# Starting the feed-forward product inside attention's last quarter, with the first adapter folded into W1

### What does this kernel compute?

```python
# x: [8, 2048, 1024]
q = (x @ Wq.T).reshape(b, t, 8, 256)
kv_latent = x @ Wkv_down.T                              # 64 wide
k = (kv_latent @ Wk_up.T).reshape(b, t, 8, 256)
v = (kv_latent @ Wv_up.T).reshape(b, t, 8, 256)
attn = softmax(einsum('bqhd,bkhd->bhqk', q, k) / 16)
a = einsum('bhqk,bkhd->bqhd', attn, v).reshape(b, t, 2048) @ Wo.T
z = layernorm(x + a)
lt = z[:, 1:17]; even = lt[:, ::2]; odd = lt[:, 1::2]   # 8 tokens each
m1 = (even[:, :4, :, None] * odd[:, :4, None, :]).reshape(b, 4096, 1024)
m2 = (even[:, 4:, :, None] * odd[:, 4:, None, :]).reshape(b, 1024, 4096)
h = gelu(z @ W1.T + scale * einsum('bsd,bhd->bsh', z, m1) + b1)
out = h @ W2.T + scale * einsum('bsh,boh->bso', h, m2) + b2
return layernorm(z + out)
```

### What does the change do?

It does five things together.

- The split z (`zt`) lies over the queries' buffer `QS`; a head's part is free when its scores of the last quarter are done, and z tile c of the first block is loaded there during the last quarter and split.
- The first adapter is folded into each W1 tile ahead of its split: ScalarE makes the outer product in halves (`outer_w1`, eight 128x128 scalings a tile), VectorE adds it (`fold_w1`). `u4`, its spreading and `add_m1` go. W1 is loaded three tiles ahead, still into two buffers.
- Division by the row sums goes pair by pair of heads, over DRAM (`spread_r`) instead of by matmuls (`spread_rc`); the output map and statistics of the quarter before take slots spread over the quarter, and the norm partly in the next. Which engine makes eA is chosen by a running balance of the two.
- The last quarter's output map, statistics and norm run among F1 tiles 0 to 4.
- The W1 work of the last F1 tile of a group (`split_late`) moves among the F2 tiles that follow.

```diff
+def piece_slots(qi):
+    return [13 + i * (37 if qi == NQB - 1 else 48) // 32 for i in range(32)]
+def norm_slots(qi):
+    return [53 + k * 10 // 16 if qi == NQB - 1 else 64 + k * 12 // 16 for k in range(16)]
...
+ZLOAD = {max(8 * c + 10, 15): c for c in range(7)}
+ZSPLIT = {max(8 * c + 14, 19): c for c in range(7)}
...
 def scalar_makes_eA(u):
-    qi, r = divmod(u, 64)
-    if qi == 0:
-        return r % 5 in (1, 3)
-    return 4 <= r <= 13 or (16 <= r <= 30 and r % 2 == 0) or r == 48 or r >= 51
+    return EA_SHARE[u]
...
+def split_late(k):
+    return k % 4 == 3 and k % HCN > 3
+def late_step(m):
+    gg = m // DC
+    return HCN * (gg // NG) + 4 * (gg % NG + 1) + 3 if gg % NG < NG - 1 else None
...
# DMA queue
+        def load_z(tb, c):
+            if tb == 0:
+                e.wait_ge(pe_S, 64 * (NQB - 1) + 8 * (c + 1))
+                e.wait_ge(s_z1, 256)
+            elif c == 0:
+                e.wait_ge(pe_f1, HCN * tb)
+            e.dma_start(out=z_(c, 1).bitcast(F32),
+                        in_=z1d[c * 128:(c + 1) * 128, tb * TB:(tb + 1) * TB]).then_inc(s_zc[c], 16)
+        def load_w1(n):
+            if n < 2:
+                e.wait_ge(pe_S, NU - 8)
+            ge(e, v_w1, n - 1)
+            e.dma_start(out=w1f[:, (n % 2) * D:(n % 2 + 1) * D], in_=w1p[n % HCN]).then_inc(s_w1[n % 2], 16)
...
-                if k + 2 < NTB * HCN:
-                    load_w1(k + 2)
+                if k + 3 < NTB * HCN:
+                    load_w1(k + 3)
...
# TensorE
         weighted(NU - 1)
-        for lc in range(4):
-            spread_rc(NQB - 1, lc)
-        for d in range(DC):
-            y_map(NQB - 1, d, 0)
-            y_map(NQB - 1, d, 1)
-        for d in range(DC):
-            ln1_mean(NQB - 1, d)
-            ln1_sq(NQB - 1, d)
...
                 tb, hc = divmod(k, HCN)
-                s = k % 2
-                if hc == 0:
-                    u4(tb)
-                    if tb == 0:
-                        e.wait_ge(v_ev, 1)
+                if k == 2:
+                    for d in range(DC):
+                        y_map(NQB - 1, d, 0)
+                        y_map(NQB - 1, d, 1)
+                if k == 3:
+                    for d in range(DC):
+                        ln1_mean(NQB - 1, d)
+                        ln1_sq(NQB - 1, d)
...
# VectorE
+        def fold_w1(n, half):
+            ws = slice((n % 2) * D + half * 512, (n % 2) * D + (half + 1) * 512)
+            if half == 0:
+                e.wait_ge(s_w1[n % 2], 16 * (n // 2 + 1))
+            e.wait_ge(a_o1, 2 * n + half + 1)
+            e.tensor_add(w1f[:, ws], w1f[:, ws], w1t[:]).then_inc(v_w1f)
...
             if kind == "F1":
                 tb, hc = divmod(k, HCN)
-                add_m1(k)
-                if k + 2 < NTB * HCN:
+                if k == 1:
+                    residual(NQB - 1, 0)
+                split_h(k)
...
+                if k + 3 < NTB * HCN and not split_late(k):
+                    fold_w1(k + 3, 0)
+                if k + 2 < NTB * HCN and not split_late(k):
                     split_w1(k + 2)
-                split_h(k)
...
+                if k + 3 < NTB * HCN and not split_late(k):
+                    fold_w1(k + 3, 1)
...
-                j = k - (tb * NG + NG - 2) * DC
-                add_r2(k)
+                n = late_step(k)
+                if n is not None and k % DC == 1 and n + 2 < NTB * HCN:
+                    split_w1(n + 2)
+                if n is not None and k % DC in (3, 4) and n + 3 < NTB * HCN:
+                    fold_w1(n + 3, k % DC - 3)
...
# ScalarE
+        def outer_w1(n, half):
+            R, b = divmod(n, 8)
+            if n % 2 == 0 and half == 0:
+                e.wait_ge(s_ev1[b // 2], 16 * (R + 1))
+            ge(e, v_w1f, 2 * n + half)
+            for c in range(4):
+                o = (4 * half + c) * 16 + 2 * (R % 4) + 1
+                op = e.activation(out=w1t[:, c * 128:(c + 1) * 128], in_=evb1[:, b * 128:(b + 1) * 128],
+                                  func=AF.Copy, scale=z1cols[:, o:o + 1])
+            op.then_inc(a_o1)
...
         def gelu(n):
             hc = n % HCN
-            e.wait_ge(v_m1, n + 1)
+            e.wait_ge(pe_f1, n + 1)
```

More of the change, by code:

```diff
@@ L26 @@
 NU = NQB * H * KC // 2
+def piece_slots(qi):
+    return [13 + i * (37 if qi == NQB - 1 else 48) // 32 for i in range(32)]
+def norm_slots(qi):
+    return [53 + k * 10 // 16 if qi == NQB - 1 else 64 + k * 12 // 16 for k in range(16)]
+PIECE, PIECE_AT, NORM = {}, {}, {}
+for _qi in range(1, NQB):
+    for _i, _r in enumerate(piece_slots(_qi)):
+        PIECE[64 * _qi + _r] = _i
+        PIECE_AT[_qi, _i] = 64 * _qi + _r
+    for _k, _r in enumerate(norm_slots(_qi)):
+        NORM.setdefault(64 * _qi + _r, []).append((_qi - 1, _k))
@@ new lines @@
+SPLIT_AT = {}
+for _q in range(NQB - 1):
+    for _lc in range(4):
+        if _lc == 3:
+            SPLIT_AT[64 * _q + 75] = (_q, _lc)
+        elif _q == 0:
+            SPLIT_AT[64 + 3 + 2 * _lc] = (_q, _lc)
+        else:
+            SPLIT_AT[64 * _q + (38, 45, 59)[_lc]] = (_q, _lc)
+for _lc in range(3):
+    SPLIT_AT[64 * (NQB - 1) + (38, 45, 59)[_lc]] = (NQB - 1, _lc)
+BMAP = {3 + m * 57 // 32: m for m in range(32)}
+BTILE = {3 + (4 * i + 3) * 57 // 32 + 1: i for i in range(8)}
+WOLOAD = {3 + (2 * fc - fc % 4 - 4) * 57 // 32 + 1: fc for fc in range(4, 16)}
@@ new lines, with extra_work @@
+ZLOAD = {max(8 * c + 10, 15): c for c in range(7)}
+ZSPLIT = {max(8 * c + 14, 19): c for c in range(7)}
+def extra_work(u):
+    qi, r = divmod(u, 64)
+    act = vec = 0
+    if u >= 8 and r % 8 == 2:
+        act += 1
+    if u >= 16 and r % 16 == 9:
+        vec += 1
+    if u in SPLIT_AT:
+        act += 1
+        vec += 1
+    if qi == 0 and r in BTILE:
+        act += 1
+        vec += 1
+    vec += len(NORM.get(u, ()))
+    if qi == NQB - 1:
+        if r in ZSPLIT:
+            act += 1.7
+            vec += 1.8
+        if r in (8, 9):
+            vec += 1.8
+        if r in (60, 62):
+            act += 2.1
+        if r in (61, 62):
+            vec += 1
+    i = PIECE.get(u - 1)
+    if i is not None and i < 16 and i % 2 == 1:
+        vec += 1
+    i = PIECE.get(u + 2)
+    if i is not None and i >= 16 and i % 2 == 1:
+        act += 1
+    return act, vec
@@ L29, in scalar_makes_eA, with share_eA @@
+def share_eA():
+    out, lead = [], 0.0
+    for u in range(NU):
+        act, vec = extra_work(u)
+        lead += (1.12 + 0.62 * act) - (1.22 + 0.68 * vec)
+        mine = lead + 1.12 / 2 <= 0.74 / 2 + 0.0
+        lead += 1.12 if mine else -0.74
+        lead = max(-1.6, min(1.6, lead))
+        out.append(mine)
+    return out
+EA_SHARE = share_eA()
 def scalar_makes_eA(u):
-    qi, r = divmod(u, 64)
-    if qi == 0:
-        return r % 5 in (1, 3)
-    return 4 <= r <= 13 or (16 <= r <= 30 and r % 2 == 0) or r == 48 or r >= 51
+    return EA_SHARE[u]
@@ L191, in build_nc, with z_, h_, w1_ @@
     w2B = sb(es_ffn, "w2B", [128, 3 * 512], F32R, "right")
-    evb = sb(es_ffn, "evb", [128, 1024], F32, "right")
-    ubc = sb(es_ffn, "ubc", [128, TB], F32, "right")
-    hf = sb(es_ffn, "hf", [128, TB], F32, "right")
     sqf = sb(es_ffn, "sqf", [128, 2 * 512], F32, "right")
-    oddA = sb(es_ffn, "oddA", [128, DC * 4], F32R, "right")
-    oddB = sb(es_ffn, "oddB", [128, DC * 4], F32R, "right")
+    def z_(c, second):
+        return zt[:, (2 * c + second) * TB:(2 * c + second + 1) * TB]
+    def h_(slot, second):
+        o = 2 * (7 - slot) + second
+        return ht[:, o * TB:(o + 1) * TB]
+    def w1_(n, second):
+        s = 2 * (1 - n % 2) + second
+        return w1m[:, s * D:(s + 1) * D]
     def even_tmp(m):
@@ new lines, in move_u, with spread_r @@
+            e.dma_start(out=rsm[(h % 2) * 64:(h % 2) * 64 + 64, (P_ % 2) * 8:(P_ % 2 + 1) * 8],
+                        in_=us[64:65, :].rearrange("o (p c) -> o p c", c=8)).then_inc(s_ua[hq % 2], 16)
+        def spread_r(P_):
+            e.wait_ge(v_rc, P_ + 1)
+            e.dma_start(out=rsd[P_].rearrange("(p c) -> p c", c=8),
+                        in_=rsm[:, (P_ % 2) * 8:(P_ % 2 + 1) * 8]).then_inc(s_rd, 16)
+            e.wait_ge(s_rd, 16 * (P_ + 1))
+            ge(e, v_un, P_ - 1)
+            for par in range(2):
+                e.dma_start(out=rb[64 * par:64 * par + 64, (P_ % 2) * 512:(P_ % 2 + 1) * 512],
+                            in_=bass.AP(tensor=rsd.tensor, offset=rsd.offset + P_ * 1024 + par * 512,
+                                        ap=[[0, 64], [1, 512]])).then_inc(s_rb[P_ % 2], 16)
@@ new lines, in store_even, with load_even1 @@
+        def store_even():
+            e.wait_ge(v_ev, 4)
+            for i in range(4):
+                e.dma_start(out=evd.rearrange("r i o -> i r o")[i:i + 1],
+                            in_=sqs[8 + 2 * i:9 + 2 * i, :].rearrange("p (r o) -> p r o", r=4)).then_inc(s_evd, 16)
+            for i in range(4):
+                e.dma_start(out=ev1d[i:i + 1, :], in_=evb1[2 * i:2 * i + 1, :]).then_inc(s_evd, 16)
```

(229 more changed lines are left out.)

310 lines of the change are left out of this document (110 added, 200 removed).

### Where does the old version spend its time?

The page is one execution under the profiler, slowest core; times in us unless marked ns, Lnnn a source line. Parts: engine busy times, 40 slices in busy tenths (PEclk is TensorE's granted clock), DMA queues, the critical chain, the costliest instruction groups (busy, mean ns, idle before and its releaser), DMA issues.

```text
span 1875.2 us, 22409 instructions; the slowest of 8 cores (1857.3 to 1875.2 us)
## 1 busy us (share of the span) xinstructions
PE 1691.6 (90%) x6768; PEld 1207.0 (64%) x6768; DVE 1203.3 (64%) x1342; ACT 994.9 (53%) x1469; POOL 2.5 (0%) x7
## 2 busy tenths in 40 slices
PE   6897999988988996369999999999999999999994
PEld 3674555644644654138777787776687777877772
DVE  2565799887888884335566656665565565566444
ACT  1565788687788772225445444455344454445441
POOL 0000000000000000000000000000000000000000
PEclk9898999998998997779999999999999999999997
DMA  7535300003003002332322333223152223223012
GB/s 220 134 102 156 100 12 9 7 9 96 10 10 96 10 6 96 100 131 74 110 71 88 111 91 104 92 91 112 57 158 88 93 85 106 92 93 115 24 40 90
DMA packets 73189, 153.91 MB, mean 82 GB/s; under 512 B 14680, under 2 KB 18792, under 8 KB 73072
## 3 DMA queue, kind: packets, MB, share of 16 engines
q1 hardware_dynamic: 68464, 144.09, 25.3%
q10 hardware_dynamic: 4608, 8.39, 1.3%
HBM read 127.16 MB, written 16.83 MB: 77 GB/s over the span
## 4 chain that ended last, share of the span: by engine, by line
PE 73%; DVE 9%; ACT 7%; issue 6%; DMA 3%; SPq 1%; DVEq 0%; ACTq 0%
PE psHa L707 12%; PE psHb L707 12%; PE psOa L725 9%; PE psOb L725 9%; PE psSb L564 3%; PE psUb L576 2%; PE psUb L577 2%; PE psSa L564 2%; PE psUa L576 2%; PE psUa L577 2%; PE psYa L622 1%; PE psHb L687 1%; PE psYb L626 1%; PE psHa L685 1%; ACT xr L1173 1%
## 5 line engine op out<-in xcount | busy, mean ns | idle before, releaser
L905 DVE SCALAR_TENSOR_TENSOR eB<-eA,xr 128x1024 fp32r<-128x1024 f32 x256 | 310.1, 1220 | 37.1 <-ACT eA L1177 20.8
L1212 ACT ACTIVATE w1A<-w1f 128x1024 fp32r<-128x1024 f32 x64 | 67.8, 1060 | 296.7 <-PE psHb L707 124.9
L725 PE MATMUL psOa<-hA,w2A 128*128 128x512 f32 x512 | 161.8, 397 | 24.9 <-DVE r L1009 21.7
L1173 ACT ACTIVATE xr<-psSa,Ub 128x1024 f32<-128x1024 f32 x128 | 144.1, 1126 | 70.3 <-PE psSa L564 63.7
L1225 ACT ACTIVATE hf<-evb,z1cols 128x128 f32<-128x128 f32 x500 | 158.4, 388 | 20.7 <-DVE hB L994 20.7
L725 PE MATMUL psOb<-hA,w2A 128*128 128x512 f32 x512 | 160.3, 394 | 0.4 <-DVE r L1009 0.4
L725 PE MATMUL psOa<-hB,w2B 128*128 128x512 f32 x512 | 158.9, 392 | 0.0
L707 PE MATMUL psHb<-zA,w1A 128*128 128x512 f32 x512 | 157.8, 389 | 0.2 <-issue 0.2
L1234 ACT ACTIVATE w2A<-w2f 128x512 fp32r<-128x512 f32 x128 | 80.5, 629 | 146.1 <-DVE w2f L975 51.4
L707 PE MATMUL psHa<-zA,w1A 128*128 128x512 f32 x512 | 157.9, 390 | 0.0
L725 PE MATMUL psOb<-hB,w2B 128*128 128x512 f32 x512 | 157.7, 389 | 0.0
(11 more groups left out here) (203 smaller groups left out, 2984.3 us busy)
## 6 DMA issues: line engine op xcount, KB each, us to landing
w1f<-w1p SPq DMA_DIRECT2D x64, 512.0 KB, 4.7
w2f<-w2p SPq DMA_DIRECT2D x128, 256.0 KB, 2.7
sqf<-z1d SPq DMA_DIRECT2D x20, 512.0 KB, 4.0
wqs<-wq SPq DMA_DIRECT2D x16, 512.0 KB, 8.2
xf<-xT SPq DMA_DIRECT2D x16, 512.0 KB, 5.0
wos<-woT SPq DMA_DIRECT2D x16, 512.0 KB, 4.5
xqb<-xT SPq DMA_DIRECT2D x32, 256.0 KB, 5.0
z1d<-xqb SPq DMA_DIRECT2D x32, 256.0 KB, 3.9
```

The source lines that it names most:

```text
L725: mm = e.matmul(psO[s][:, half * 512:(half + 1) * 512], w[:, ws], halves(hh, slot, half), start=(q == 0 and w is w2A), stop=(q == 3 and w ...
L905: e.scalar_tensor_tensor(eB[:, ss], eA[:, ss], -(CS - 1.0), xr[:, ss], op0=ALU.mult, op1=ALU.add).then_inc(v_eb)
L1173: e.activation(out=xr[:, ss], in_=psS[u % 2][:], func=AF.Exp, bias=Ub[:, col:col + 1], scale=1.0).then_inc(a_x)
```

### How fast was the old version?

| what | value |
|---|---|
| time, median of 3 runs | 1870.95 us (1870.91 to 1876.46) |
| profiled execution | 1876.74 us; span of the slowest core 1875.2 us |
| busy share | TensorE 90%, VectorE 64%, ScalarE 53% |
| chain that ended last | TensorE 73%, VectorE 9%, ScalarE 7%, issue 6%, DMA 3% |
| 329 to 376 us (with map and norm of a quarter) | TensorE 47.00 of 47 us, VectorE 39.88, ScalarE 32.33 |
| 376 to 423 us (without) | TensorE 40.45 of 47 us, VectorE 40.82, ScalarE 40.26 |
| 752 to 799 us (after attention) | TensorE 15.84 of 47 us, granted clock 0.69 |
| 893 to 940 us (feed-forward) | TensorE 47.00 of 47 us, VectorE 27.24, ScalarE 20.40 |
| one F1 tile on TensorE | 7.25 us (32 matmuls) |
| scaling of 128x128 on ScalarE (second adapter) | 388 ns, 500 of them in the trace |

### What was predicted before the run?

TensorE was taken to set the pace around the change. From 1870.95 us, 70 (early feed-forward start), 17 (group heads), 7 (adapter's map) and 20 (attention, net) come off: 1757 us, 1722 to 1806 in 8 of 10 cases.

### What happened to the run time?

Faster: a run takes 4.8% less time than it did.

The changed kernel takes 1783.38 us (median of 4 runs, 1783.19 to 1784.45), the kernel before beside it 1873.7 us: a ratio of 0.9519, interval 0.9499 to 0.9539, or 90.3 us less. Forecast were 1757 us with a range of 1722 to 1806.

What follows compares the result with a forecast made beforehand.

Steps and rivals of the forecast that it cites:

- the last quarter's serial tail: Between last attention product and first feed-forward product: division, output map, norm, z store, z load and split in series, 110.9 us.
- 41 us of tail work and waits: Left in that gap: output map and statistics, perhaps 28 us at full clock, plus 13 for first W1 tiles and waits.
- feed-forward starts on those tokens at once ... That saves about 70 us: After attention: the first 1024 tokens have z complete during the last quarter, so feed-forward need not wait; about 70 us saved.
- The waits at the group heads: Third W2 product of most groups waits for VectorE behind adapter addition and W1 split, 21.7 us; about 17 saved.
- The adapter's map at the second block: Second token block: the adapter's map, 32 products as in the first block, goes; 7 us saved.
- 20 us net: Attention: spread output map and norm fill waits, row-sum products go, z splits in the last quarter take part back.
- TensorE's waits for the exponentials: Attention: stretches where TensorE waits, 23.0 us in two rows; spreading output map and norm should fill some.
- the row-sum products: Attention: these TensorE products go; counted within the 20 us net, without a size of their own.
- The way to a slower kernel: W1 load, fold, split per 7.25 us product: if late, 48 of 64 tiles take 10.2 us, 1899 us; slower 0.06.

### Why the time was lower, and 26 us above the forecast

**The main cause of the gain is that the feed-forward no longer waits for the last quarter's serial tail.** From the last attention product to the ninth F1 tile it took 200.1 us before and 133.2 after, 66.9 of the 93.6 us between the two profiled spans. The forecast was 70 us there, because the feed-forward starts at once on tokens whose z is ready, and only 41 us of tail work and waits remain. The size held: eight F1 tiles and the F2 tiles among them took 89.0 us before, so 44.2 remain in the 133.2. The reason held in part. With the tail put back ahead of the feed-forward and z loaded only after the last store, as in the kernel before, but all else as changed, the kernel took 1806.77 us: 23.4 above 1783.38. In that run the passage is 169.9 us. So the early start shortens the passage by 36.7 us, and 30 of the 66.9 came without it. The trace shows 26 of these between the store of z and the second F1 tile (54.0 us before, 28.0 in that run): z tiles load into eight places of their own instead of through two staging tiles, the first F1 tile consumes them as they arrive, and the adapter's product is off this path. That this is why is read from the trace, not run apart. The step that claims too much is "feed-forward starts on those tokens at once ... That saves about 70 us": it books as overlap what shorter work gives as well.

**Of the 23.4 us of the early start, the ready z is worth 14.2 and the overlap with the tail 9.2.** With the tail alone put first the kernel took 1792.58 us. Two F1 tiles fit into the wait for the last division; the output map and the statistics still cost TensorE their time, and F1 tiles wait while they run. The early start is worth less in time than in the passage, since the loads and splits of z lengthen the last quarter: 147.8 us as against 137.7 in the run that splits z later.

**The waits at the group heads went, as forecast, but 18 us of the gain were taken back by a term that the forecast lacked.** TensorE's 21.7 us of waits for VectorE at the third F2 tile of a group, of which 17 were forecast to be saved, fell to 1.9. Yet from the ninth to the last F1 tile of the first block the gain only moved from 84.4 to 86.4 us, as each F1 matmul came after 232.8 ns instead of 226.7, and each F2 matmul after 231.3 instead of 227.1, at a granted clock of 1.00 both times, which is the upper of the two levels, 2.4 GHz. The cause is where the two operands of a matmul lie against each other. By laying z over the queries' buffer and W1 over the keys, the change moved them to different bytes modulo 512. With z moved by 128 bytes and W2 by 64, and no instruction changed, the kernel took 1765.14 us and both intervals were 226.8 ns. The reverse on the kernel before, W1 and W2 moved by 128 bytes, gave 232.6 and 232.5 ns and 1894.98 us, 1.0% slower. In the run with equal placing, five groups take 290.2 us (826.6 to 1116.8 us, slowest core) as against 299.2 before and 296.7 after the change: without the slow matmuls the clean group heads are worth 9.0 us in five groups. That rate would be 25 us in 14 groups, but the second block doesn't show it: from its first to its last F1 tile it took 409.4 us in that run and 410.5 before, since its first eight F1 tiles took 97.4 us instead of 89.5 (see below on W1). The missing term explains 18.2 of the 26 us between forecast and result. Set against the forecast between the two profiled spans, the feed-forward's regular stretches fell short by 18.5 us, the passage by 3.1 and attention by 2.5, and the boundary between the blocks gave 3.7 more.

**The adapter's map at the second block was forecast at 7 us; the boundary gained 10.7.** It rose from 86.4 to 97.1 us between the last F1 tile of the first block and the first of the second. The map's 32 products at 227 ns are 7.3 of it; the rest was not isolated.

**Attention was forecast at 20 us net, and gained 17.5.** The two middle quarters gave 30.8, and the last took 11.5 back. With the old slots for the output map and norm and the old choice of the engine for eA in the middle quarters these took 137.2 and 136.4 us as against 124.1 and 128.6, and 138.3 and 145.2 before. As forecast, TensorE's waits for the exponentials shrank there: 3.5 us in the two quarters, 20.5 with the old slots, 13.2 before. But part of this is work moved on. VectorE is busy 112.87 us in the first of them, and 120.06 with the old slots, although it makes the first part of more exponentials (eA, 36 against 33): 14 norm steps, 9.2 us, now stand in the next quarter. The last quarter gets 28 such steps instead of 15, and with the z splits it grows. The forecast named the row-sum products as well. Without them TensorE's granted clock stays at 1.00 in the second middle quarter, where before it was at 0.50 for 13.6 us; that is up to 6.8 of its 16.6 us.

**The way to a slower kernel did not open.** Feared was a W1 chain of load, fold and split over 7.25 us. TensorE waited for a W1 tile 2.4 us in all; loads land in 4.1 us at the median and 6.5 at worst, and tiles of F2 stand between the groups. Where they don't, the chain does come too late: at the seventh of the eight F1 tiles that open the second block TensorE waited 2.2 us for W1, and in the run with equal placing, whose matmuls are faster, 3.9 us and its granted clock was 0.50, the lower level, for 6.8 us from the end of that wait on.

The Trainium skill, page "SBUF — State Buffer", section "A bandwidth-pool intuition that's wrong (but worth ruling out)", gives TensorE a second independent read port for weight loads. Taken alone, that suggests that it doesn't matter where weights lie against the moving rows; here it does (226.8 against 232.8 ns), and the measurement decides.

### What carries over to other kernels?

When a change moves tiles to new addresses, compare the start-to-start interval of the same matmul before and after, at the same granted clock: a loss of 1.8 to 2.7% on each of 4096 matmuls shows in no list of waits, and it hid nearly the whole gain of the group heads here. Try giving the two operands of a matmul the same start modulo 512 bytes, with a pad, before looking for contention. And to learn what an overlap is worth, put the work back in its old order inside the new kernel; the old gap also holds work that other parts of the change have shortened.

### What did the runs show of the hardware?

The unexpected finding is the interval of a 512-column f32r matmul at the upper clock level. Starting bytes modulo 512 of moving rows and weights, with the interval (mean; slowest core):

| kernel, product | rows | weights | ns |
|---|---|---|---|
| before, F1 and F2 | 480 | 480 | 226.7, 227.1 |
| after, F1 | 96 | 224 | 232.8 |
| after, F2 | 96 | 32 | 231.3 |
| equal placing, F1 | 224 | 224 | 226.8 |
| equal placing, F2 | 96 | 96 | 226.8 |
| before with W1, W2 moved | 480 | 352 | 232.6, 232.5 |

Within a tile the operands step by multiples of 512 bytes against each other, so all distances in the fast rows are such multiples. On the slowest cores a distance of 64 bytes cost 4 ns a matmul and one of 128 bytes 5 to 6. Other distances were not tried, and what in the chip makes the difference is open. In attention, scores and weighted sums came at 231 to 234 ns in both kernels; the queries start at 96 and the keys at 224. Whether another placing would help there was not tried either.
